# Softmax denominators of an eight-core cross attention: two VectorE adds leave, two TensorE products come

## The edit

VectorE's `add_tail` and `add_to_run` are gone. GpSimd still makes eight adds a head, now over the slots (1, 2, 3), (4, 5, 6) and (7, 8, 9, 10, 11). The slots 0 and 12 are multiplied with ones straight from `probs`. So TensorE has five blocks of denominators a head where it had three, in slots 4, 9, 12, 13 (slot 0 of the next head) and 16 (slot 3 of the next head); before they were in slots 12 and 15. The diff:

```diff
--- before.py
+++ after.py
@@ -66,20 +66,20 @@
 KEY_ORDER = (NT - 1, *range(NT - 1))
 EXTRA_PAIRS = (0, 2, 10)
 assert NT + len(EXTRA_PAIRS) == PAIRS
-RUNS = ((1, 2, 4, 5), (6, 7, 8), (9, 10, 11, 12))
+RUNS = ((1, 2, 3), (4, 5, 6), (7, 8, 9, 10, 11))
+SINGLES = (0, 12)
 ADDS = sum(len(r) - 1 for r in RUNS)
 ADDED_AT = {t: sum(len(x) - 1 for x in RUNS[:j]) + max(i, 1) for j, r in enumerate(RUNS) for i, t in enumerate(r)}
-SHORT, PARTNER = 0, 3
-TAIL_SLOTS = (9, 10)
-LONG_SLOTS = (12, NT)
-
 
 CONTEXTS = {4: (0, 1, 2), 6: (3, 4), 8: (5, 6), 10: (7, 8), 12: (9, 10), NT: (11, 12)}
-BLOCKS = {12: (1,), NT + 2: (0, 2)}
-BLOCK_ORDER = [run for at in sorted(BLOCKS) for run in BLOCKS[at]]
+BLOCKS = {4: ((None, 0),), 9: ((0, None),), 12: ((1, None),), NT: ((None, 12),), NT + 3: ((2, None),)}
+BLOCK_ORDER = [block for at in sorted(BLOCKS) for block in BLOCKS[at]]
+RUN_BLOCK = {run: i for i, (run, _) in enumerate(BLOCK_ORDER) if run is not None}
+SINGLE_BLOCK = {tile: i for i, (_, tile) in enumerate(BLOCK_ORDER) if tile is not None}
 NB = len(BLOCK_ORDER)
 assert [t for at in sorted(CONTEXTS) for t in CONTEXTS[at]] == list(range(NT))
-assert sorted([*ADDED_AT, SHORT, PARTNER]) == list(range(NT)) and sorted(BLOCK_ORDER) == list(range(len(RUNS)))
+assert sorted([*ADDED_AT, *SINGLES]) == list(range(NT)) and sorted(SINGLE_BLOCK) == sorted(SINGLES)
+assert sorted(RUN_BLOCK) == list(range(len(RUNS)))
 
 COPY_SLOT = 2
 RECIP_SLOTS = (3, 4, 5)
@@ -244,7 +244,7 @@
         first_ready, first_read = sem("first_ready"), sem("first_read")
         neg_ready, neg_turned, neg_stacked = sem("neg_ready"), sem("neg_turned"), sem("neg_stacked")
         second_ready, exp_done = sem("second_ready"), sem("exp_done")
-        added, tail_added, run_added = sem("added"), sem("tail_added"), sem("run_added")
+        added = sem("added")
         denom_done, recip_done = sem("denom_done"), sem("recip_done")
         context_done, context_copied = sem("context_done"), sem("context_copied")
         attn_done, attn_hi, attn_lo = sem("attn_done"), sem("attn_hi"), sem("attn_lo")
@@ -421,7 +421,7 @@
             def add_run(n, j):
                 run = RUNS[j]
                 if n >= 1:
-                    pool.wait_ge(denom_done, (n - 1) * NB + BLOCK_ORDER.index(j) + 1)
+                    pool.wait_ge(denom_done, (n - 1) * NB + RUN_BLOCK[j] + 1)
                 for i in range(1, len(run)):
                     count = n * ADDS + ADDED_AT[run[i]]
                     pool.wait_ge(exp_done, exps(n, run[i]))
@@ -553,10 +553,8 @@
                     act.wait_ge(context_done, (n - 1) * NT + t + 1)
                     if t in ADDED_AT:
                         act.wait_ge(added, (n - 1) * ADDS + ADDED_AT[t])
-                    elif t == SHORT:
-                        act.wait_ge(tail_added, n * HALVES)
                     else:
-                        act.wait_ge(run_added, n * HALVES)
+                        act.wait_ge(denom_done, (n - 1) * NB + SINGLE_BLOCK[t] + 1)
                 for h in range(HALVES):
                     j = n * TILES + t * HALVES + h
                     act.wait_ge(second_ready, j + 1)
@@ -697,20 +695,6 @@
 
                 nc.vector.transpose(neg_max_t[:, :], neg_max[:, :]).then_inc(neg_turned, 1)
 
-            def add_tail(n, h):
-                columns = slice(h * BANK, (h + 1) * BANK)
-                dve.wait_ge(exp_done, exps(n, max(SHORT, PARTNER)))
-                dve.wait_ge(context_done, n * NT + PARTNER + 1)
-                nc.vector.tensor_tensor(probs[0:TL, PARTNER, columns], probs[0:TL, PARTNER, columns],
-                                        probs[0:TL, SHORT, columns], ALU.add).then_inc(tail_added, 1)
-
-            def add_to_run(n, h):
-                columns = slice(h * BANK, (h + 1) * BANK)
-                dve.wait_ge(tail_added, n * HALVES + h + 1)
-                dve.wait_ge(added, n * ADDS + ADDED_AT[RUNS[0][-1]])
-                nc.vector.tensor_tensor(run_sum[:, 0, columns], run_sum[:, 0, columns], probs[:, PARTNER, columns],
-                                        ALU.add).then_inc(run_added, 1)
-
             def take_reciprocals(n, step):
 
                 if step == 0:
@@ -775,13 +759,6 @@
                     low_keys(*K_ORDER[-1])
             for n in range(NKV):
                 for t in range(NT):
-                    if t in TAIL_SLOTS:
-                        add_tail(n, TAIL_SLOTS.index(t))
-                    for h, at in enumerate(LONG_SLOTS):
-                        if at == t:
-                            add_to_run(n, h)
-                        elif at == t + NT and n >= 1:
-                            add_to_run(n - 1, h)
                     if n >= 1 and t in RECIP_SLOTS:
                         take_reciprocals(n - 1, RECIP_SLOTS.index(t))
                     for p in range(pairs_before(n * NT + t), pairs_before(n * NT + t + 1)):
@@ -793,9 +770,6 @@
                     for j, at in WO_AT.items():
                         if at == (n, t):
                             wo_low(j)
-            for h, at in enumerate(LONG_SLOTS):
-                if at >= NT:
-                    add_to_run(NKV - 1, h)
             for i in range(len(RECIP_SLOTS)):
                 take_reciprocals(NKV - 1, i)
             divide(NKV - 1)
@@ -961,11 +935,18 @@
                                             skip_group_check=True)
                 last.then_inc(context_done, 1)
 
-            def denominators(n, run):
-                pe.wait_ge(*((run_added, (n + 1) * HALVES) if run == 0 else (added, n * ADDS + ADDED_AT[RUNS[run][-1]])))
+            def denominators(n, block):
+                run, tile = block
+                if run is None:
+                    pe.wait_ge(exp_done, exps(n, tile))
+                    source, rows = probs[:, tile], rows_of(KEY_ORDER[tile])
+                else:
+                    pe.wait_ge(added, n * ADDS + ADDED_AT[RUNS[run][-1]])
+                    source, rows = run_sum[:, run], P
                 for h in range(GH):
-                    last = nc.tensor.matmul(denom_ps[h * HD:(h + 1) * HD, :], ones[:, :], run_sum[:, run, h * QN:(h + 1) * QN],
-                                            start=False, stop=run == BLOCK_ORDER[-1], skip_group_check=True)
+                    last = nc.tensor.matmul(denom_ps[h * HD:(h + 1) * HD, :], ones[0:rows, :],
+                                            source[0:rows, h * QN:(h + 1) * QN], start=False,
+                                            stop=block == BLOCK_ORDER[-1], skip_group_check=True)
                 last.then_inc(denom_done, 1)
 
             def batch(n, at, pairs=()):
@@ -1026,7 +1007,8 @@
             batch(NKV - 1, NT)
             for u in range(UN):
                 o_product(u, O_TILES)
-            batch(NKV - 1, NT + 2)
+            for at in sorted(at for at in {*CONTEXTS, *BLOCKS} if at > NT):
+                batch(NKV - 1, at)
 
             def o_lora(u):
                 qt, nn = divmod(u, H // BANK)
```

## The computation

```python
def _lora_linear(x, W, A, B):
    return x @ W + SCALING * (x @ A @ B)
q = _lora_linear(hidden_states, Wq, Aq, Bq).reshape(bsz, q_len, NH, HD)
k = _lora_linear(traces, Wk, Ak, Bk).reshape(bsz, t_len, NKV, HD)
v = _lora_linear(traces, Wv, Av, Bv).reshape(bsz, t_len, NKV, HD)
...
scores = jnp.einsum('bhqd,bhtd->bhqt', q, k) / jnp.sqrt(jnp.asarray(HD, q.dtype))
attn = jax.nn.softmax(scores, axis=-1)
context = jnp.einsum('bhqt,bhtd->bhqd', attn, v)
...
out = _lora_linear(context, Wo, Ao, Bo)
return hidden_states + out
```

## Where the time went without the edit

| | us |
|---|---|
| median of 3 executions | 374.67 |
| the three executions | 374.12, 379.18, 374.67 |
| span of the profiled execution, core 0, the slowest | 374.9 |
| spans of the eight cores | 370.2 to 374.9 |
| PE busy | 327.4 (87%) |
| DVE busy | 276.1 (74%) |
| ACT busy | 192.1 (51%) |
| POOL busy | 182.3 (49%) |

### Profiler output for the unedited kernel

How to read it: one execution, slowest core, us unless ns; L and a number is a source line. 1 busy time by engine, 2 the same in 40 slices (tenths; PEclk the granted TensorE clock), 3 DMA queues, 4 the chain that set the end, 5 groups by cost and what they waited for, 6 DMA issues and landing times. The chain is left out here.

```text
span 374.9 us, 5852 instructions; the slowest of 8 cores (370.2 to 374.9 us)
## 1 busy us (share of the span) xinstructions
PE 327.4 (87%) x2276; PEld 231.8 (62%) x2276; DVE 276.1 (74%) x319; ACT 192.1 (51%) x368; POOL 182.3 (49%) x92
## 2 busy tenths in 40 slices
PE   4879899999799998896997897797797889969986
PEld 3779799999798864463563453364354456546655
DVE  2388973058389879889889989979989985922473
ACT  3384844167111576375465366367358347835620
POOL 2000702105001189487387568548648628985940
PEclk9989999999899999898798899989999889979999
DMA  7998899972900000400400300400250000230023
GB/s 174 237 303 212 193 243 247 259 193 70 231 12 0 2 0 4 106 3 1 110 0 2 108 2 0 109 2 0 74 148 3 0 0 3 71 99 2 0 87 139
DMA packets 18027, 32.29 MB, mean 86 GB/s; under 512 B 2256, under 2 KB 11984, under 8 KB 18000
## 3 DMA queue, kind: packets, MB, share of 16 engines
q1 hardware_dynamic: 18000, 31.92, 32.6%
HBM read 23.82 MB, written 3.15 MB: 72 GB/s over the span
## 5 line engine op out<-in xcount | busy, mean ns | idle before, releaser
L563 ACT ACTIVATE probs<-bank 128x512 f32<-128x512 f32 (+1 forms) x208 | 111.8, 599 | 78.6 <-PE bank L945 78.1
L682 DVE TENSOR_REDUCE part_max<-first 128x1 f32<-128x804 f32 x128 | 122.9, 983 | 20.8 <-PE first L932 19.7
L430 POOL TENSOR_TENSOR run_sum<-run_sum,probs 128x1024 f32<-128x1024 f32 x40 | 101.2, 2530 | 27.9 <-ACT probs L563 24.2
L932 PE MATMUL first<-k_stack,q_stack 96*128 96x402 f32 x256 | 77.1, 384 | 28.0 <-DVE part_max L682 25.8
L945 PE MATMUL bank<-q_stack,k_stack 128*128 128x512 f32 (+1 forms) x208 | 84.3, 445 | 0.5 <-ACT probs L563 0.3
L430 POOL TENSOR_TENSOR run_sum<-probs 128x1024 f32<-128x1024 f32 x24 | 58.6, 2440 | 45.3 <-ACT probs L563 33.4
L932 PEld LDWEIGHTS first<-k_stack,q_stack 96*128 96x128 f32 x256 | 47.2, 203 | 51.3 <-DVE part_max L682 41.2
L959 PE MATMUL bank<-probs,values 128*32 128x256 f32 (+1 forms) x832 | 60.2, 402 | 0.0
L945 PEld LDWEIGHTS bank<-q_stack,k_stack 128*128 128x128 f32 (+1 forms) x208 | 37.2, 197 | 26.1 <-issue 16.0
L399 POOL TENSOR_TENSOR values<-v_parts 128x256 f32<-128x256 f32 (+1 forms) x13 | 9.6, 736 | 64.1 <-ACT v_parts L502 64.1
L959 PEld LDWEIGHTS bank<-probs,values 128*32 128x32 f32 (+1 forms) x832 | 21.5, 111 | 27.8 <-ACT probs L563 11.9
(11 more groups left out here) (82 smaller groups left out, 337.3 us busy)
## 6 DMA issues: line engine op xcount, KB each, us to landing
k_stack<-keys SPq DMA_DIRECT2D x24, 201.0 KB, 4.0
wq_raw<-in_wq SPq DMA_DIRECT2D x7, 512.0 KB, 10.4
ctx_raw<-in_ctxT SPq DMA_DIRECT2D x16, 192.0 KB, 8.0
q_stack<-q_scr SPq DMA_DIRECT2D x24, 128.0 KB, 3.2
wo_raw<-in_wo SPq DMA_DIRECT2D x5, 512.0 KB, 4.6
wq_raw<-in_wkv SPq DMA_DIRECT2D x8, 256.0 KB, 5.3
ctx_raw<-in_ctxT SPq DMA_DIRECT2D x16, 128.0 KB, 5.3
q_scr<-queries SPq DMA_DIRECT2D x4, 512.0 KB, 8.2
```

What stands on the lines that cost most here:

```text
L430: nc.gpsimd.tensor_tensor(run_sum[:, j, :], probs[:, run[0], :] if i == 1 else run_sum[:, j, :], probs[:, run[i], :], ALU.add).then_inc(ad ...
L563: nc.scalar.activation(probs[0:rows, t, h * BANK:(h + 1) * BANK], second[j % NSB][0:rows, :], ACT.Exp, scale=SCALE).then_inc(exp_done, 1)
L682: nc.vector.tensor_reduce(part_max[:, u, half:half + 1], first[:, 2 * half:2 * half + 2, 0:CH], AX.XY, ALU.max).then_inc(first_read, 1)
L932: last = nc.tensor.matmul(first[:, c, 0:CH], q_stack[n % NS][0:S3, u * P:(u + 1) * P], k_stack[n % NS][0:S3, c * CH:(c + 1) * CH], start=T ...
```

## Timing with the edit

New time over old: 0.911, so faster.

The changed kernel takes 342.64 us (median of 4 runs, 341.71 to 344.5), against 374.86 us before: a ratio of 0.911, 95% interval 0.905 to 0.917. It is faster by 9%, three times the forecast's 10 us.

The account below looks back on a forecast made before the run. TensorE and VectorE were taken to bound the heads in turns. Seven heads gaining 1.6 us each give 11 us: 374.7 - 11 + 1.8 (last head) - 1.6 (end wait) = 363.9, settled at 364.5 us, range 358 to 371.5 us.

Parts of the forecast that it names:

- its sum for a head: Each of seven heads: 4.4 idle - 1.4 blocks - 0.4 product change - 1.0 idle staying = 1.6 us gained.
- the clock: TensorE's granted clock: no term in the sum; only a danger that denser TensorE is granted a lower one.
- the new products: Two more TensorE blocks of ones a head: 1.4 us, plus 0.4 us for one more change between product kinds.
- TensorE's idle time: Ahead of the first scores, waiting for VectorE's maxima: 4.4 us a head, of which 1 us would stay.
- Why the adds cost so much: VectorE's long adds between reductions: 7.0 us a head go, but only TensorE's idle time can be won.
- The last head: No first scores, so it pays 1.8 us in full; at its end a 1.6 us wait for VectorE's last add goes.
- ScalarE's later copy: ScalarE's copy waits for a block one slot later, which may eat a little in each head.
- The rival outcome: Lower clock, ScalarE stalls, new products plainly added in eight heads, hardly any idle time gone: about 384 us; slower, chance 0.06.

## Looking back

### Why the forecast had the direction right and the size wrong

The kernel walks over eight key heads. VectorE reads 16 pairs of first scores a head for the row maxima, and TensorE may go on to a new pair only when the one two before it has been read. Before the change, four two-input adds of VectorE for the softmax sums stood among these reductions. The main cause of the gain is that these adds are gone from between the reductions. This was shown with GpSimd's adds grouped as before and TensorE's two new products with ones in place: with four additions of the same size in the old places, on data that nobody reads or waits for, the kernel took 378.6 us (1.010 of the kernel before), and without them 345.1 us (0.915).

The forecast was a gain of 10 us, the measured one is 32 us. The steps that failed are two terms of its sum for a head: the clock, which it put at nothing, and the new products, which it charged with twice their cost. Of the 21 us between the sum and the result, 16 us lie in the five middle heads, where 1.6 us each were forecast and 4.8 us measured, 3 us in the last two heads and 1 us ahead of the first head's end.

**TensorE's idle time, right.** The forecast said that TensorE stood idle for 4.4 us a head waiting for maxima, that the adds took 7.0 us of VectorE, and that 1 us of the idle time would stay. In the five middle heads of the profiled cores TensorE's whole idle time was 4.6 us for a head of 29.6 us before and 1.0 us for one of 25.0 us after.

**Why the adds cost so much, not seen.** The forecast took their 1.8 us as given. Alone such an add takes 0.67 us; before, most of them waited for a running add of GpSimd to end. Put into the same places of the changed kernel, four one-input reductions of 0.67 us cost 0.6 us a head, and four additions of 1.31 us in the mean (two stretched to about 1.95 us, two at 0.68) cost 4.3 us a head. This agrees with the Trainium skill, page "SBUF — State Buffer", section "Who interferes with whom": there a VectorE instruction with two SBUF inputs contends with a GpSimd instruction that reads SBUF, and `tensor_reduce` on trn2 does not. The traces of these two runs agree, with 674 to 2,882 ns for the additions and 665 to 682 ns for the reductions.

**The price of the new blocks, mis-sized.** A block is TensorE's products of one tile with ones. The forecast took 1.4 us a head for the two new blocks, from the busy time of the three old ones, and 0.4 us for one more change between kinds of product, 1.8 us in all. With the two blocks left out a middle head of the changed kernel took 24.12 us instead of 24.98: they cost 0.86 us. The old blocks mostly stood alone, at 0.61 to 0.64 us, and some ran at the lower clock, at 1.08 us for the same 8 products; in company a block takes about 0.5 us (16 products in 1.07 us at full clock).

**The clock, missing from the sum.** The forecast let the clock appear only as a danger, of a denser TensorE being granted less. The opposite happened: between 160 and 300 us the granted clock rose from 0.93 to 1.00. In the kernel before, some stretches of 3 us (PE, PEld, DVE, ACT, POOL busy, then the granted clock) read:

```profile
200.00:203.00 3.00, 1.67 (x12) 0.87 (x13) 3.00 (x3) 2.31 (x5) 2.61 (x2) 0.95 0.00 0
203.00:206.00 3.00, 3.00 (x13) 1.44 (x14) 3.00 (x3) 0.36 (x1) 0.99 (x1) 0.50 0.03 5
206.00:209.00 3.00, 3.00 (x18) 1.88 (x21) 2.70 (x3) 1.92 (x4) 2.20 (x1) 0.50 0.00 0
...
212.00:215.00 3.00, 1.81 (x13) 1.04 (x14) 3.00 (x5) 0.05 (x1) 0.00 (x0) 1.00 0.46 114
...
218.00:221.00 3.00, 3.00 (x32) 2.09 (x32) 2.72 (x5) 2.56 (x5) 1.72 (x2) 1.00 0.00 0
```

After a stretch with TensorE busy for 1.67 of 3 us, the clock stood at 0.50, the 1.2 GHz level, for 6 us; TensorE was fully "busy" and did 13 and 18 products where it does 32 at full clock. The Trainium skill, page "TensorE: Matmul & The Clock Gate", section "What's actually happening", has the same direction: the default is throttled and activity releases it. Not every such stretch was followed by a fall: after the one with 1.81 us busy the clock stayed at 1.00. TensorE's busy time in the middle heads was 25.0 us a head before and 24.0 after, with 0.86 us of new work in the latter, so the old work became 1.9 us cheaper; that all of this is the clock's doing is an inference from the rows, as no run changed the clock alone. Not all of it was on the path: with the kernel before made denser by 12 repeated products a head in its idle time, the clock rose to 0.97 to 0.995 and the kernel became 1.0% faster; on the cores at 0.995 a middle head took 28.8 instead of 29.8 us.

So a middle head's account, in TensorE's time, reads -3.6 idle, -1.9 clock and +0.9 blocks, -4.6 us on the profiled cores, where the forecast had -3.4, 0 and +1.8, -1.6 us. Three times the forecast's gain came mainly of two errors of 1 to 2 us a head, which pointed the same way.

**The last head, wrong in sign.** The forecast charged the last head 1.8 us and credited 1.6 us at its end, 0.2 us longer in all, and gave the seventh 1.6 us. The seventh became 1.4 us shorter (26.8 to 25.4), the last 3.4 us (27.8 to 24.4). With the old grouping of GpSimd's adds, and additions in the old places for which nobody waits, the last head took 25.5 us, and the same without any additions: 2.3 us of its gain come of nobody waiting for VectorE. The remaining 1.1 us come of the new grouping. In the seventh head the additions' own time cost 3.0 us with the old grouping (27.1 against 24.1 us), 0.7 us with the new one. The timeline of the kernel before shows the place: two adds of GpSimd, which met VectorE's additions and its two-input instructions on the output weights, took 9.54 us, and TensorE stood still for 3.12 us. Without the additions, with the old grouping, two such adds took 5.74 us, and that stall was gone.

```profile
323.86 9.54 POOL L430 TENSOR_TENSOR run_sum<-run_sum,probs 128x1024 f32<-128x1024 f32 x2
...
333.46 1.08 PE L967 MATMUL bank<-run_sum,ones 128*32 128x256 f32 x8 [3.12 <-POOL run_sum L430]
```

Another 2.9 us were gained up to the first head's end, where VectorE's adds stood too. They are the cause there as well: that head ended at 155.6 us before, at 155.4 and 155.9 us with additions on idle data, at 152.5 and 152.7 us without, and at 152.9 us with one-input reductions.

**ScalarE's later copy** was expected to eat a little; in the changed kernel its waits show no effect on TensorE, which idles for 1.0 us a head in all. **The rival outcome**, 384 us, needed the new blocks as a plain addition and the idle time to stay: 378.6 us was measured where both held, with additions left in their places.

### What to carry to other kernels

When two engines hand each other work through a shallow buffer, look at what stands between the hand-overs in the slower one's order. Here instructions that came to 5.2 us, two of the four stretched to three times their lone length, cost 4.3 us, and instructions of 2.7 us at their lone length cost 0.6 us. Compare the shortest and the median duration of one form: if they differ by two or three times, find out whom it waits for before taking the mean as its price. When idle time of TensorE is removed, price the work that stays at full clock and not by the mean of the old rows.

### What the runs showed of the hardware that was not expected

- A two-input add of VectorE, 512 float32 columns in SBUF, takes 0.67 us alone and up to 2.88 us when it has to wait for an add of GpSimd under way, mostly 1.94; the one of 2.86 us ended 0.56 us after GpSimd's (240.89 against 240.33). A one-input reduction of the same columns took 665 to 682 ns all 32 times.
- The wait also goes the other way: two adds of GpSimd, 4.8 us otherwise, took 9.54 us beside VectorE's two-input instructions, while two of VectorE's additions in that time took 0.68 us each.
- The clock stood at its lower level, 0.50, for 6 us after TensorE had stood idle twice for only 1.28 and 1.33 us. With 12 repeated products a head in its idle time the clock was higher, 0.968 to 0.995 by core, and the kernel 1.0% faster.
